# One sequence per core through attention and two feed-forward passes: later constants and stores first in the projection, reciprocals and transfers moved in the attention

## The chip, the cores and the metric

One Trainium2 chip, eight cores. Each core runs the same program on its own data and never talks to another. The metric is the device time of the slowest core in microseconds (us).

## The reference, cut to what matters

```python
x = L0_attn_a_x                                   # (4, 2048, 256)
x = x + attn(_layernorm(x), W_q, W_k, W_v, W_o, b_o)   # 16 heads of 16, causal
x = x + ffn(_layernorm(x), ...)                   # 256 -> 1024, butterfly, gelu, butterfly, -> 256
x = x + mix(_layernorm(x), ...)                   # a decayed running sum, then r * ((mixed @ Wv) @ Wo)
x = x + ffn(_layernorm(x), ...)                   # the same weights again
```

Each core holds one sequence of 2048 rows (a sequence is shared by two cores, each of which writes half of its rows). All operands are float32; to keep its precision, the kernel splits many of them into a high and a low part and multiplies three of the four products. The butterflies are folded into two matrices on the chip while the attention starts.

## The kernel before, in words

The program has three blocks, one after the other. At a block's end all five engines meet: none starts the next block before the last of them, the issuing of DMAs by SyncE (SP) included, is through with its own list.

**Projection** (`project_phase`). Four blocks of 512 rows, j = 0 to 3. For each, VectorE (DVE) takes the statistics and normalises, GpSimd (POOL) makes the inverse deviation, TensorE (PE) turns the rows (L539) and makes q and k (L554) and v (L563), ScalarE (ACT) and DVE take q and k out of PSUM in a high and a low part (L513, L441). SP stores these parts to DRAM (`store`, L355), and later `first_unit` (L594) loads them back in the layout of the attention, twelve transfers for each block of rows (`operand_load`, L588, 64 KB each); `first_loaded[j]` counts them. Between this work stands work on the butterfly weights: POOL's `low_paths` (L405, six operations for each of two matrices), ACT's `first_products` (L263) and DVE's `second_products` (L273). After its last product PE runs GAP_FILL products on a tile of zeros (L580): fills, whose result nobody reads.

**Attention** (`attention_phase`). Four units of four heads. A unit has N = 68 steps. In a step s of unit u PE makes two banks of scores (L1013), ACT takes their exponential (L989), PE multiplies them with the values (L1075), and ahead of that, by LEAD = 44 steps, PE makes unscaled scores once more (L1047) in which DVE looks for the maximum of each row (the peak, L854, L857, L861). Two pairs of PSUM banks serve the peaks, so PE can't start the peak after next while DVE has not read one. The first 44 peaks of unit 0 come before any score: the lead, steps -44 to -1. In the lead PE also composes the butterfly matrices at fixed steps (`matrices`, from steps -41, -28, -24, -22 and -8, a piece at each step), and each lead step has fills, LEAD_WARM: one, or two where a whole 128x512 peak stands in a step without such a piece.

The order of all this is a table of steps (`Steps.plan`). Each of the four groups of 512 queries g ends at a tile c (4, 17, 38, 67). At c + 4 ACT copies the result (L995), at c + 5 SP stores it (`ctx`, L757) and spreads its row sums over the partitions (`sums`, L760), and at c + 16 DVE takes their reciprocal (L938) and SP stores it (`inv`, L766). For group 3 these steps fall into the next unit (c + 5 = step 4, c + 16 = step 15). In steps 1 to 12 of a unit SP also loads the next unit's operands, 256 KB a step.

In the last unit, from step 24 on, no peaks are left. From there SP fetches what the passes need (`fetch_for_passes`, from step FETCH = 24, one item a step), and block 0 of the passes is prepared in between: POOL scales its sums by the reciprocals (L1965), DVE splits W_o (L870) and the scaled sums (L875, L877), PE multiplies them at steps 38 to 41 (L1104), then come sum, statistics, normalised rows and, at steps 52 and 53, their transposition (L1114).

**Passes** (`block_passes`): four first and two second feed-forward blocks. The change leaves them alone.

Of the kernel before, what the change touches and what calls it, by code (L numbers as in the profile page):

```python
# [12 lines left out]
P = 128  # L13
# [6 lines left out]
CT = D // P  # L20
# [7 lines left out]
GAP_FILL = 20  # L28
LEAD_WARM = (0,), (0, 1)
# [33 lines left out]
class Steps:  # L63
# [14 lines left out]
    def __init__(self):  # L78
# [7 lines left out]
        for g in range(GROUPS):  # L86
# [25 lines left out]
            self.add("inv_store", c + 16, (g,))  # L112
# [178 lines left out]
def project_phase(nc, k, w):  # L291

    with ExitStack() as ctx:  # L293
# [23 lines left out]
        paths_loaded = sem("a_paths_loaded")  # L317
# [16 lines left out]
        def _(sp):  # L334
# [4 lines left out]
            def late_inputs():  # L339

                for i in range(2):
                    sp.dma_start(k.paths[:, i], w.path_weights[:, i]).then_inc(paths_loaded, 16)
                for dst, i in ((k.row_bias[:, 0], 0), (k.row_bias[:, 1], 1), (k.bias_rest, 2)):
                    sp.dma_start(dst, w.rows[0, i].unsqueeze(0).broadcast_to([P, D])).then_inc(rows_loaded, 16)
# [20 lines left out]
            def body(b, j):  # L365
                if not (b == BATCH - 1 and j >= BPS - 2):
                    load(b, j + 2) if j + 2 < BPS else load(b + 1, j + 2 - BPS)
                if (b, j) == (0, 0):
                    late_inputs()
# [11 lines left out]
        def _(pool):  # L381
# [14 lines left out]
            def low_paths(which):  # L396

                for m in range(1, LOW):
                    here = k.paths[:, which, :, path_columns(m)].rearrange("p t (r j) -> p t r j", r=2)
                    before = k.paths[:, which, :, path_columns(m - 1)]  # L400
                    if m == 1:
                        pool.wait_ge(paths_loaded, 2 * 16)
# [14 lines left out]
            def body(b, j):  # L417
# [4 lines left out]
                if j < 2:  # L422
                    low_paths(j)
# [58 lines left out]
        def _(act):  # L482
# [21 lines left out]
            def body(b, j):  # L504
# [16 lines left out]
                if j < HIGH:  # L521
                    act.wait_ge(k.small_loaded, 3 * 16)
                    if j == 0:
                        late_inputs()
# [69 lines left out]
def first_unit(k, sp, j):  # L594

    sp.wait_ge(k.parts_stored[j % 2], 16 * 2 * CT * (j // 2 + 1))
    apart(sp)
    for i in range(ST.PIECES):
        operand_load(k, sp, 0, 0, i, j)
# [9 lines left out]
def attention_phase(nc, k, w):  # L609


    with ExitStack() as ctx:  # L612
# [48 lines left out]
        FETCH = 24  # L661
# [4 lines left out]
        FIRST_TURN = 52  # L666
# [33 lines left out]
        def _(sp):  # L700
            for j in range(BPS - 2, BPS):
                first_unit(k, sp, j)
# [3 lines left out]
            def fetch_for_passes(i):  # L706
                if i == 0:
                    sp.wait_ge(values_ready, UNITS)
                    for z in range(2):
# [4 lines left out]
                elif i == 1:  # L714
                    sp.dma_start(k.wo_raw[:], w.W_o.rearrange("(t p) n -> p t n", p=P)).then_inc(k.wo_loaded, 16)
                elif i == 2:
                    sp.dma_start(k.x_all[:, 0], k.x_tiles[0]).then_inc(k.x_zero, 16)
                elif i < 7:
                    if i == 3:
                        sp.wait_ge(k.matrix_stored, 16 * 2)  # L720
                    dram, raw = k.pieces[i - 3][:2]
                    sp.dma_start(raw, dram).then_inc(k.weights_loaded[i - 3], 16)
                elif i == 7:
                    sp.wait_ge(ctx_stored[1], 16 * ((G // 2) * (UNITS - 1) + 1))
                    k.load_sums(sp, 1)
                else:
                    sp.dma_start(k.x_all[:, i - 7], k.x_tiles[i - 7]).then_inc(k.x_first, 16)
                if i == 7 + NBLK - 1:
# [4 lines left out]
            def step(u, z, s, before, after):  # L733
# [33 lines left out]
                if u == UNITS - 1 and FETCH <= s < FETCH + 7 + NBLK:  # L767
                    fetch_for_passes(s - FETCH)
# [9 lines left out]
        def _(pool):  # L778
# [21 lines left out]
            def first_block(s):  # L800
                if s == FETCH + 4:
                    k.normalise(pool, 0)
                elif s == FETCH + 8:
                    k.add_bias(pool, 0)
                elif s == 46:
# [40 lines left out]
        def _(dve):  # L846
# [18 lines left out]
            def first_block(s):  # L865

                if s == FETCH + 9:
# [5 lines left out]
                elif s == FETCH + 10:  # L873
# [5 lines left out]
                elif s in (FETCH + 12, FETCH + 14, FETCH + 16, FETCH + 18):  # L879
                    i = (s - FETCH - 12) // 2  # L880
# [6 lines left out]
                elif s == 44:  # L887
# [12 lines left out]
                elif s == 48:  # L900
# [6 lines left out]
                elif s == FIRST_TURN + 2:  # L907
# [36 lines left out]
        def _(act):  # L944

            def matrices():

                act.activation(k.decay[:, 0], k.channel[:, 0], ACT.Exp).then_inc(decay_step, 1)
# [5 lines left out]
                act.wait_ge(up_copied, HT)  # L954
                for m in range(HIGH):
# [43 lines left out]
        def _(pe):  # L999
# [96 lines left out]
            def first_block(s):  # L1096
                if 38 <= s < 38 + TT:
                    a = s - 38
# [1024 lines left out]
```

## Time and profile before

| | |
|---|---|
| median of 3 runs | 732.11 us (748.08, 728.7, 732.11) |
| the profiled execution, own time | 723.2 us |
| its slowest core, span | 720.4 us (the eight cores: 712.1 to 720.4) |
| PE busy | 647.3 us, 90% |
| DVE busy | 542.9 us, 75% |
| ACT busy | 433.9 us, 60% |
| POOL busy | 170.2 us, 24% |

The span in 40 slices of 18 us, busy tenths, with the granted TensorE clock in tenths of 2.4 GHz:

```profile
PE   1789798899999999999999999879899799897987
DVE  4795499988999989999998999291076787766632
PEclk9889799999999999999999999979899999998989
```

The projection lasts from 0 to 76.8 us, the lead from there to about 139, the four units to 511, the passes to the end. Since PE is busy nearly everywhere, the slices where it isn't (the fifth, and the one at 470 us) and where its clock is lower are the places to look at.

### The profile page before, as it was taken

How to read it: one execution, taken by the hardware profiler on the slowest of the kernel's cores; microseconds unless marked ns; L12 is line 12 of the kernel's file. 1: busy time of each engine (PE TensorE's matmuls, PEld its weight loads, DVE VectorE, ACT ScalarE, POOL GpSimd, SP SyncE). 2: the span in 40 equal slices, each digit the busy share in tenths (PEclk: the TensorE clock that was granted, in tenths of full speed). 3: DMA queues.
4: the chain of work that ended last, by engine and by line, in shares of the span. 5: the costliest groups of instructions: out<-in, count | busy, mean ns of one | idle time of the engine just before them, and what ended most of it. 6: DMA issues, size and time to landing. Idle time of an engine off the chain costs nothing. (4 is left out here: it accounts for less than half of the span.)

```text
span 720.4 us, 13085 instructions; the slowest of 8 cores (712.1 to 720.4 us)
## 1 busy us (share of the span) xinstructions
PE 647.3 (90%) x4964; PEld 380.6 (53%) x4964; DVE 542.9 (75%) x735; ACT 433.9 (60%) x815; POOL 170.2 (24%) x328
## 2 busy tenths in 40 slices
PE   1789798899999999999999999879899799897987
PEld 1677343434434444344444444233588788686957
DVE  4795499988999989999998999291076787766632
ACT  2554148377788877888878888849536151633141
POOL 1450134211202222013121031270632322202020
PEclk9889799999999999999999999979899999998989
DMA  6959811192000840007400000660110000000000
GB/s 192 292 183 202 205 42 59 21 200 48 3 17 3 135 91 4 17 2 123 102 4 19 1 18 32 172 186 25 55 56 24 1 0 1 1 1 0 1 30 29
DMA packets 26214, 46.76 MB, mean 65 GB/s; under 512 B 7272, under 2 KB 13544, under 8 KB 24488
## 3 DMA queue, kind: packets, MB, share of 16 engines
q1 hardware_dynamic: 25288, 42.99, 24.6%
q10 hardware_dynamic: 864, 2.95, 1.3%
q8 instruction: 39, 0.64, 0.4%
q14 instruction: 23, 0.19, 0.1%
HBM read 29.54 MB, written 15.86 MB: 63 GB/s over the span
## 5 line engine op out<-in xcount | busy, mean ns | idle before, releaser
L989 ACT ACTIVATE prob<-p_score 128x512 f32<-128x512 f32 x510 | 277.1, 611 | 74.0 <-PE p_score L1013 65.5
L854 DVE TENSOR_REDUCE part_max<-p_peak 128x2 f32<-128x1024 f32 x224 | 267.5, 1216 | 27.3 <-PE p_peak L1047 25.0
L1047 PE MATMUL p_peak<-k_op,q_op 48*128 48x512 f32 (+3 forms) x640 | 195.6, 424 | 0.0
L1013 PE MATMUL p_score<-q_op,k_op 50*128 50x512 f32 (+3 forms) x601 | 189.4, 408 | 3.6 <-DVE part_max L854 1.5
L1075 PE MATMUL p_out<-prob,v_op 128*32 128x256 f32 (+3 forms) x2008 | 166.7, 410 | 0.9 <-ACT o_t L995 0.4
L1013 PEld LDWEIGHTS p_score<-q_op,k_op 50*128 50x128 f32 x601 | 87.6, 186 | 97.0 <-DVE part_max L854 49.9
L796 POOL TENSOR_SCALAR_AFFINE_SELECT prob<-prob 128x256 f32<-128x256 f32 (+1 forms) x112 | 52.0, 481 | 193.0 <-ACT prob L989 193.0
L1047 PEld LDWEIGHTS p_peak<-k_op,q_op 48*128 48x128 f32 x640 | 88.0, 187 | 14.2 <-issue 13.8
L1075 PEld LDWEIGHTS p_out<-prob,v_op 128*32 128x32 f32 x2008 | 41.3, 108 | 75.2 <-issue 39.3
L1758 PE MATMUL d_h<-x_t,up_half 128*128 128x512 f32 x288 | 74.4, 418 | 4.8 <-PEq L612 2.7
L1771 PE MATMUL d_y<-down_half,d_hidden 128*128 128x256 f32 x576 | 75.3, 292 | 3.6 <-DVE d_hidden L1497 3.6
L1771 PEld LDWEIGHTS d_y<-down_half,d_hidden 128*128 128x128 f32 x576 | 73.2, 199 | 4.8 <-DVE d_hidden L1497 4.6
L1497 DVE TENSOR_TENSOR d_hidden<-d_gelu,d_hidden 128x512 fp32r<-128x512 f32 x48 | 33.3, 702 | 47.0 <-ACT d_hidden L1659 46.6
L1758 PEld LDWEIGHTS d_h<-x_t,up_half 128*128 128x128 f32 x288 | 57.9, 205 | 18.4 <-issue 3.2
L1655 ACT ACTIVATE d_gelu<-d_h,hidden_bias 128x512 f32<-128x512 f32 x48 | 33.1, 689 | 34.4 <-PE d_h L1758 34.1
L857 DVE TENSOR_REDUCE part_max<-p_peak 128x8 f32<-128x1024 f32 x32 | 39.2, 1224 | 14.6 <-PE p_peak L1047 14.4
L1617 ACT ACTIVATE x_t<-d_turn 128x512 fp32r<-128x512 f32 x10 | 5.4, 595 | 66.0 <-PE d_turn L1706 66.0
L580 PE MATMUL p_peak<-idle 128*128 128x512 bf16 x70 | 25.3, 399 | 9.9 <-PEq L293 6.2
L1979 POOL TENSOR_SCALAR d_var_eps<-d_mean_var 128x4 f32<-128x4 f32 x10 | 2.3, 228 | 126.5 <-DVE d_mean_var L1399 122.2
L554 PE MATMUL a_qk<-a_xt,w_half 128*128 128x512 f32 x96 | 28.1, 458 | 2.1 <-DVE a_xt L448 2.1
L1039 PE MATMUL p_peak<-above,pick 128*128 128x256 bf16 (+1 forms) x160 | 28.6, 262 | 0.0
L554 PEld LDWEIGHTS a_qk<-a_xt,w_half 128*128 128x128 f32 x96 | 21.6, 230 | 7.5 <-issue 2.5
(169 smaller groups left out, 677.1 us busy)
## 6 DMA issues: line engine op xcount, KB each, us to landing
q_op<-q_parts SPq DMA_DIRECT2D x18, 256.0 KB, 8.6
k_op<-k_parts SPq DMA_DIRECT2D x18, 256.0 KB, 8.6
q_parts<-a_parts SPq DMA_DIRECT2D x8, 512.0 KB, 6.4
k_parts<-a_parts SPq DMA_DIRECT2D x8, 512.0 KB, 10.0
ctx<-o_t SPq DMA_DIRECT2D x16, 256.0 KB, 2.0
x_early<-in_x SPq DMA_DIRECT2D x4, 512.0 KB, 7.8
num<-ctx SPq DMA_DIRECT2D x16, 128.0 KB
inv_rows<-inv SPq DMA_DIRECT2D x16, 128.0 KB
```

Of the source, the lines that this page charges most:

```text
L554: ins = pe.matmul(p_qk[:, m], w_half[l][:, c, m * P:(m + 1) * P], xt[r][:, z, c], start=(c == 0 and l + r == 0), stop=(c == CT - 1 and l = ...
L796: ins = pool.affine_select(out=part, in_=part, compare_op=ALU.is_ge, fill=0.0, base=0, pattern=[[0, part.shape[1]], [1, P]], channel_multi ...
L854: dve.tensor_reduce(part_max[:, g, 2 * p:2 * p + 2, at], tile, AX.X, ALU.max)\
L857: dve.tensor_reduce(part_max[:, g, 2 * p:2 * p + 2, SLOTS - 1:SLOTS + 3], tile.rearrange("p b (x w) -> p b x w", w=P), AX.X, ALU.max)\
L989: act.activation(prob[:, i % ST.PBUF, par, :], bank_of(u, z, s, par), ACT.Exp, scale=SCALE)\
L1013: return pe.matmul(out[:, at:at + n], k_op[z][half(par, ROWS), p, kb * P:(kb + 1) * P], q_op[z][half(par, ROWS), p, q0:q0 + n], start=True ...
L1047: return pe.matmul(bank[:, at:at + n], q_op[y][half(par, PROD), p, q0:q0 + P], k_op[y][half(par, PROD), p, key:key + n], start=start, stop ...
L1075: return pe.matmul(p_o[32 * h:32 * h + 2 * HD, q0:q0 + n], v_op[y][:, kb, h, :], prob[:, slot, h % 2, at:at + n], start=start, stop=stop, ...
L1497: dve.tensor_tensor(hidden[1][:, m], gelu[:, m % RAW], hidden[0][:, m], ALU.subtract)\
L1655: act.activation(gelu[:, m % RAW], p_h[:, m % 2], ACT.Gelu, bias=k.hidden_bias[:, m:m + 1]).then_inc(gelu_done, 1)
L1758: ins = pe.matmul(p_h[:, m % 2], k.up_half[l][:, c, m * P:(m + 1) * P], x_t[r][:, c], start=(c == 0 and l + r == 0), stop=(c == CT - 1 and ...
L1771: ins = pe.matmul(p_y[:, a], hidden[l][:, m, a * P:(a + 1) * P], k.down_half[r][:, m], start=(m == 0 and l + r == 0), stop=(m == HT - 1 an ...
```

## The change

It has six parts.

1. In the projection the loads of the path weights, of three bias rows and of ACT's late inputs come one or two blocks of rows later, and POOL's `low_paths` moves from blocks 0 and 1 to blocks 2 and 3.
2. SP issues the loads of block 0's operands only after the store of block 1, and the loads of blocks 1 to 3 not before the attention's own list. So its stores of blocks 2 and 3 follow one another. In the attention SP issues the q half of these loads and ACT the k half, six for each block and queue, ahead of ACT's first activations (block 3's after its eighth copy).
3. GAP_FILL is 24 instead of 20, and LEAD_WARM gives each lead step one fill more.
4. The reciprocal of the sums and its store come at c + 9 instead of c + 16, for every group of every unit.
5. In the last unit the transfers for the passes go by step: W_o, block 0 and the four pieces of weights at steps 2 to 7, blocks 1 to 3 at 8 to 10, sums and reciprocals of block 0 at 13 and 15, of block 1 at 24 and 30.
6. The preparation of block 0 is spread from step 20 on: PE's products with W_o at 28 to 31, the transposition at 44 and 45, POOL's and DVE's parts between.

```diff
-GAP_FILL = 20
-LEAD_WARM = (0,), (0, 1)
+GAP_FILL = 24
+LEAD_WARM = (0, 1), (0, 1, 0)
...
-            self.add("inv_store", c + 16, (g,))
+            self.add("inv_store", c + 9, (g,))
...
-                if j >= 2:
-                    first_unit(k, sp, j - 2)
+                if j == 2:
+                    for i in range(2):
+                        first_unit(k, sp, 0, i)
...
-                if j < 2:
-                    low_paths(j)
+                if j >= 2:
+                    low_paths(j - 2)
...
-def first_unit(k, sp, j):
+def first_unit(k, eng, j, which):
...
-    for i in range(ST.PIECES):
-        operand_load(k, sp, 0, 0, i, j)
+    for i in range(which, ST.PIECES, 2):
+        operand_load(k, eng, 0, 0, i, j)
...
-            for j in range(BPS - 2, BPS):
-                first_unit(k, sp, j)
+            for j in range(1, BPS):
+                first_unit(k, sp, j, 0)
...
+                elif s == 13:
                     for z in range(2):
                         sp.wait_ge(ctx_stored[z], 16 * ((G // 2) * (UNITS - 1) + (z == 0)))
+                    k.load_sums(sp, 0)
+                elif s == 15:
+                    for z in range(2):
                         sp.wait_ge(inv_stored[z], 16 * ((G // 2) * (UNITS - 1) + (z == 0)))
-                    k.load_sums(sp, 0)
                     k.load_inverse(sp, 0)
...
-                if 38 <= s < 38 + TT:
-                    a = s - 38
+                if 28 <= s < 28 + TT:
+                    a = s - 28
```

SP's list at the end of the projection and into the attention (L355 and L356 are the stores, L588 and L589 the loads of unit 0's operands q_op_53 and k_op_55; the branch rows are the block's end). Before, twelve loads stand between the last two stores:

```order
L355 DMA k_parts<-a_parts 128x2x512 x2
L588 DMA q_op_53<-q_parts 16x2x512
L588 DMA k_op_55<-k_parts 16x2x512
...
L355 DMA q_parts<-a_parts 128x2x512 x2
L355 DMA k_parts<-a_parts 128x2x512 x2
L293 UNCONDITIONAL_BRANCH
L699 UNCONDITIONAL_BRANCH
```

Now:

```order
L589 DMA q_op_53<-q_parts 16x2x512 x6
L589 DMA k_op_55<-k_parts 16x2x512 x6
L356 DMA q_parts<-a_parts 128x2x512 x2
L356 DMA k_parts<-a_parts 128x2x512 x2
...
L293 UNCONDITIONAL_BRANCH
L700 UNCONDITIONAL_BRANCH
L589 DMA q_op_53<-q_parts 16x2x512 x18
```

The loads of block 1 have moved behind the block's end, and half of all later ones to ACT.

DVE's list in unit 0, from the last peak search of the lead's transposes (L930, now L934) on; L938, now L942, is the reciprocal. Before:

```order
L930 STREAM_TRANSPOSE shift_turned<-shift_cols 32x32 x4
L854 TENSOR_REDUCE part_max<-p_peak 128x2 x22
L938 RECIPROCAL inv_sums<-sums 128x16
L857 TENSOR_REDUCE part_max<-p_peak 128x2x4 x2
L861 TENSOR_REDUCE part_max<-p_peak 128x2x2x2
```

Now:

```order
L934 STREAM_TRANSPOSE shift_turned<-shift_cols 32x32 x4
L858 TENSOR_REDUCE part_max<-p_peak 128x2 x15
L942 RECIPROCAL inv_sums<-sums 128x16
L858 TENSOR_REDUCE part_max<-p_peak 128x2 x7
L861 TENSOR_REDUCE part_max<-p_peak 128x2x4 x2
```

The reciprocal of group 0 stands seven peaks earlier in DVE's list.

## Rows read from the trace of the kernel before

**Rows 1.** Timeline, projection's end: start us, length us, engine, line, [idle before <- releaser].

```profile
66.13 4.49 PE L580 MATMUL a_turn<-idle 128*128 128x512 bf16 x20
74.04 2.32 SPq L355 DMA_DIRECT2D k_parts<-a_parts  x2
76.81 0.58 PE L580 MATMUL p_peak<-idle 128*128 128x512 bf16 x1 [6.18 <-PEq L293]
```

**Rows 2.** Timeline of 46 to 64 us: POOL, PE and DVE in the projection.

```profile
46.46 5.97 POOL L405 TENSOR_TENSOR paths<-paths 128x32 f32<-128x32 f32 x6
46.93 1.10 PE L539 MATMUL a_turn<-ident,a_xn 128*128 128x128 f32 x8 [2.27 <-DVE a_xn L1940]
47.79 7.29 PE L554 MATMUL a_qk<-a_xt,w_half 128*128 128x512 f32 x24
47.99 7.18 DVE L273 SCALAR_TENSOR_TENSOR up_x<-down_x,high_w,up_matrix 128x256 f32<-128x256 f32 x8
57.79 5.63 PE L554 MATMUL a_qk<-a_xt,w_half 128*128 128x512 f32 x24
60.09 3.26 DVE L273 SCALAR_TENSOR_TENSOR down_x<-up_x,high_w,up_matrix 128x256 f32<-128x256 f32 x8 [1.33 <-ACT up_matrix L263]
```

**Rows 3.** Windows: stretch, length, busy PE, PEld, DVE, ACT, POOL, granted clock, DMA share, GB/s.

```profile
48.00:50.00 2.00, 2.00 (x7) 1.56 (x6) 2.00 (x3) 2.00 (x5) 1.84 (x3) 0.56 0.52 180
78.00:80.00 2.00, 2.00 (x8) 0.70 (x7) 1.37 (x2) 0.00 (x0) 0.00 (x0) 0.50 1.28 103
474.00:478.00 4.00, 4.00 (x18) 1.84 (x16) 3.93 (x5) 1.08 (x2) 4.00 (x5) 0.50 0.94 229
```

**Rows 4.** Timeline of PE in the lead: the fills that open single steps.

```profile
85.41 0.56 PE L580 MATMUL p_peak<-idle 128*128 128x512 bf16 x1
110.29 0.38 PE L580 MATMUL p_peak<-idle 128*128 128x512 bf16 x1
111.56 0.38 PE L580 MATMUL p_peak<-idle 128*128 128x512 bf16 x1
```

**Rows 5.** Tile o_t: landing of ctx issued at 154.37, 246.65, 339.12, 171.19 us.

```profile
DMA to landing us min/median/max: 8.6/8.6/8.6
DMA to landing us min/median/max: 9.8/9.8/9.8
DMA to landing us min/median/max: 8.7/8.7/8.7
DMA to landing us min/median/max: 2.0/2.0/2.0
```

**Rows 6.** Timeline of DVE around group 0 of units 0, 1, 2.

```profile
153.97 12.17 DVE L854 TENSOR_REDUCE part_max<-p_peak 128x2 f32<-128x1024 f32 x10 [0.55 <-PE p_peak L1047]
249.86 4.93 DVE L854 TENSOR_REDUCE part_max<-p_peak 128x2 f32<-128x1024 f32 x4
337.48 9.84 DVE L854 TENSOR_REDUCE part_max<-p_peak 128x2 f32<-128x1024 f32 x8 [0.46 <-PE p_peak L1047]
```

**Rows 7.** Timeline of the last unit from step 24 on.

```profile
449.85 2.55 SPq L1949 DMA_DIRECT2D num<-ctx  x4
451.38 0.29 DVE L921 TENSOR_REDUCE neg_max<-part_max 128x16 f32<-128x128 f32 x1
465.12 2.34 POOL L1965 TENSOR_TENSOR num<-num,inv_rows 128x1024 f32<-128x1024 f32 x1 [11.64 <-DMA inv_rows<-inv]
468.79 1.21 DVE L875 CAST first_context<-num 128x1024 fp32r<-128x1024 f32 x1
470.03 1.63 DVE L877 TENSOR_TENSOR first_context<-num,first_context 128x1024 fp32r<-128x1024 f32 x1
471.81 1.41 PE L1104 MATMUL p_peak<-wo_half,first_context 128*128 128x256 f32 x5 [7.05 <-DVE first_context L877]
```

More of the change, by code:

```diff
@@ L316, in project_phase @@
         rows_added = sem("a_rows_added")
-        paths_loaded = sem("a_paths_loaded")
+        paths_loaded = [sem(f"a_paths_loaded{i}") for i in range(2)]
         path_step = sem("a_path_step")
@@ L337, in _, with late_inputs @@
             sp.dma_start(x_in[:, 1], x_tiles[1]).then_inc(x_loaded[1], 16)
[L339 to L344, printed above, removed]
+            def late_inputs(j):
+                if 1 <= j < 3:
+                    sp.dma_start(k.paths[:, j - 1], w.path_weights[:, j - 1]).then_inc(paths_loaded[j - 1], 16)
+                if j == 1:
+                    for dst, i in ((k.row_bias[:, 0], 0), (k.row_bias[:, 1], 1), (k.bias_rest, 2)):
+                        sp.dma_start(dst, w.rows[0, i].unsqueeze(0).broadcast_to([P, D])).then_inc(rows_loaded, 16)
             def store(b, j):
@@ L401, in low_paths @@
                     if m == 1:
-                        pool.wait_ge(paths_loaded, 2 * 16)
+                        pool.wait_ge(paths_loaded[which], 16)
                     else:
@@ L591, in operand_load @@
         .then_inc(k.loaded[z] if j is None else k.first_loaded[j], 16)
-def first_unit(k, sp, j):
-    sp.wait_ge(k.parts_stored[j % 2], 16 * 2 * CT * (j // 2 + 1))
-    apart(sp)
-    for i in range(ST.PIECES):
-        operand_load(k, sp, 0, 0, i, j)
+def first_unit(k, eng, j, which):
+    eng.wait_ge(k.parts_stored[j % 2], 16 * 2 * CT * (j // 2 + 1))
+    apart(eng)
+    for i in range(which, ST.PIECES, 2):
+        operand_load(k, eng, 0, 0, i, j)
 def ones_rows(k, sp, z):
@@ L665, in attention_phase @@
         DOWN_STORE, UP_STORE = -24, 2
-        FIRST_TURN = 52
+        FIRST_TURN = 44
+        CONVERT = 27, 29, 34, 36
         def units(eng, step):
@@ L700, in _, with fetch_for_passes @@
         def _(sp):
-            for j in range(BPS - 2, BPS):
-                first_unit(k, sp, j)
+            for j in range(1, BPS):
+                first_unit(k, sp, j, 0)
             for z in range(2):
                 ones_rows(k, sp, z)
-            def fetch_for_passes(i):
-                if i == 0:
+            def fetch_for_passes(s):
+                if s == 2:
                     sp.wait_ge(values_ready, UNITS)
+                    sp.dma_start(k.wo_raw[:], w.W_o.rearrange("(t p) n -> p t n", p=P)).then_inc(k.wo_loaded, 16)
+                elif s == 3:
+                    sp.dma_start(k.x_all[:, 0], k.x_tiles[0]).then_inc(k.x_zero, 16)
+                elif 4 <= s < 8:
+                    if s == 4:
+                        sp.wait_ge(k.matrix_stored, 16 * 2)
+                    dram, raw = k.pieces[s - 4][:2]
+                    sp.dma_start(raw, dram).then_inc(k.weights_loaded[s - 4], 16)
+                elif 8 <= s < 7 + NBLK:
+                    sp.dma_start(k.x_all[:, s - 7], k.x_tiles[s - 7]).then_inc(k.x_first, 16)
+                elif s == 13:
@@ L724, in fetch_for_passes @@
                     sp.wait_ge(ctx_stored[1], 16 * ((G // 2) * (UNITS - 1) + 1))
                     k.load_sums(sp, 1)
-                else:
-                    sp.dma_start(k.x_all[:, i - 7], k.x_tiles[i - 7]).then_inc(k.x_first, 16)
-                if i == 7 + NBLK - 1:
+                elif s == 30:
                     sp.wait_ge(k.scaled, 1)
@@ L766, in step @@
                     sp.dma_start(k.inv[v, g], inv_sums[:, g % 2]).then_inc(inv_stored[g % 2], 16)
-                if u == UNITS - 1 and FETCH <= s < FETCH + 7 + NBLK:
-                    fetch_for_passes(s - FETCH)
+                if u == UNITS - 1:
+                    fetch_for_passes(s)
                 if u == 0 and s == DOWN_STORE:
@@ L800, in first_block @@
             def first_block(s):
-                if s == FETCH + 4:
+                if s == 20:
                     k.normalise(pool, 0)
-                elif s == FETCH + 8:
+                elif s == 22:
                     k.add_bias(pool, 0)
-                elif s == 46:
+                elif s == 39:
                     k.inverse_std(pool, 1, 0)
@@ L946, in matrices @@
             def matrices():
+                for j in range(1, BPS - 1):
+                    first_unit(k, act, j, 1)
                 act.activation(k.decay[:, 0], k.channel[:, 0], ACT.Exp).then_inc(decay_step, 1)
@@ L954, in matrices @@
                 act.wait_ge(up_copied, HT)
+                first_unit(k, act, BPS - 1, 1)
                 for m in range(HIGH):
```

31 lines of the change are left out of this document (10 added, 21 removed).

## The prediction, made before the change was run

> **What bounds the kernel now.** I read the page first, then the timeline of the stretches that the change touches, then the landings of the transfers. TensorE (PE) is busy for 90% of the span, so what the change can win lies in the few places where PE stands still or runs at a lower granted clock, and what it can lose lies nearly everywhere else: an instruction more on PE, or a wait of an engine that PE waits for, is paid in full. Five things are to be seen in the rows.
>
> First, PE is through with the projection's fills at 70.62 (66.13 + 4.49), and starts the attention at 76.81, after 6.18 us of idling [rows 1]. The block's end waits for SP, whose last two stores are issued from 74.04 to 76.36.
>
> Second, POOL's path products take 46.46 to 52.43, and DVE's second products beside them take 7.18 us for eight against 3.26 us for eight alone [rows 2]. PE waits 2.27 us for DVE's rows at 46.93, and the next 24 q and k products take 7.29 us against 5.63 us for the same 24 a block later.
>
> Third, the clock. Behind the 2.27 us the granted clock is 0.56, behind the idle time at the projection's end 0.50 (that is 1.2 GHz, full being 2.4), and behind the last unit's stall of 7.05 us again 0.50, at 474 to 478 [rows 3, 7].
>
> Fourth, ctx of group 0, which SP issues one step behind the copy and among 256 KB a step of operand loads, lands after 8.6, 9.8 and 8.7 us in units 0, 1 and 2; ctx of a group without such loads beside it after 2.0 us [rows 5]. The sums follow it on the same queue.
>
> Fifth, in the last unit PE stands from 464.75 to 471.81, for a chain of transfer, POOL and DVE [rows 7].
>
> **Projection.** The last stores no longer stand behind twelve loads, so SP is done before PE, and PE's own list sets the end. How early is that? The gap of 2.27 us goes, but POOL's products now stand beside DVE's second products of the next block. By [rows 2] DVE gets through hardly any of these while POOL works: 7.18 us, less 3.26 us alone, is 3.9 us out of the 4.4 in which both ran (47.99 to 52.43). I estimate POOL to be through at about 55.6 and the last 24 q and k products to start at 57.6, as good as before (57.79). PE comes to them after some 4 us of waiting, so I charge them the slow price: 7.29 - 5.63 = 1.7. From there to the fills it was 66.13 - 57.79 = 8.3; 24 fills cost 24 x 4.49/20 = 5.4; the block's end 76.81 - 76.36 = 0.4. The attention starts at 57.6 + 8.3 + 1.7 + 5.4 + 0.4 = 73.4 instead of 76.8: **-3.4**. Bounds: -7.5 if DVE isn't held (the block then starts 2.3 earlier and has neither 1.7 nor as long a cover), -2 if it is held 1.4 longer.
>
> **The lead's clock.** PE had idled 6.18 us and its first four steps took 76.81 to 85.41, 8.6 us, at clock 0.50 [rows 1, 3, 4]. A fill took 0.58 there and 0.38 later. With 0.4 us of idling ahead of them these steps should cost 8.6 x 0.38/0.58 = 5.6: **-3.0**. The other bound is 0: the loads of block 1, now issued only after the block's end, six by SP and six by ACT, are wanted at about 81. Their issue is some 3.6 us long and a landing beside others takes 8.6 [rows 5], so they come at 80 to 86. I take no wait, and keep 3 us for the range. The Trainium skill ("DMA: Bandwidth & Descriptors", section "Issuing engines are not separate DMA queues") says that two issuing engines save only the time of the issuing and share the same 16 engines; if so, halving the list between SP and ACT brings these loads in no faster than the bytes allow, which speaks for the later end.
>
> **The extra fills of the lead.** Two neighbouring steps that PE bounds lie 111.56 - 110.29 = 1.27 us apart, more than DVE's 12.17/10 = 1.22 for a peak [rows 4, 6]. One more fill costs them 4.49/20 = 0.22. I count 22 such steps: 4.9. In the other 22 DVE is slower than PE, and the fill falls for the most part into PE's waiting: 1.4 for all of them. Half a microsecond is given back where ACT or POOL held PE up: **+5.8**. Bounds 3 and 9.7 (44 x 0.22).
>
> **Reciprocals at c + 9.** This is the largest term. SP issues the ctx of group 0 at 154.37, 246.65, 339.12; plus 8.6, 9.8, 8.7 it lands at 163.0, 256.5, 347.8 [rows 5]. DVE, from the order shown, now comes to the reciprocal after step 13 of the unit (15 peaks instead of 22). It took a peak every 1.22, and was at that place at 153.97 + 5 x 1.22 = 160.0 in unit 0, at about 252.3 in unit 1 (two of the four peaks from 249.86) and 344.9 in unit 2 (six of eight from 337.48) [rows 6]. So DVE waits 3.0, 4.2 and 2.9 us, a little of it already for the group 3 of the unit before, whose step is now 8. Queued behind the waiting reciprocal are the peaks, and PE has two pairs of banks for them, so PE stands after one or two steps. DVE is the slower of the two in this stretch (0.46 and 0.55 us of waiting for PE in ten peaks [rows 6]), so little of this is made good: **+10.0** for the three units. Bounds: 0, if sums land as in the quiet stretch (2.0), and 14 if they land one step later in each. The Trainium skill ("DMA: Bandwidth & Descriptors", section "Queues, rings and completion order") says that an increment of a semaphore lands only after every earlier write of that engine, on all its queues. That is a rule against this part of the change: a small store issued among the loads is as late as they are, and the 8.6 to 9.8 agree with it.
>
> **The clock behind these stalls.** PE's idle time of 2.27 us was followed by products that cost 1.66 more [rows 2, 3]. With two or three stalls of that kind I take 2.5 x 1.66 = **+4.0**. Bounds 0, and 10 if each goes as the one at 471.8 did.
>
> **Last unit.** The stall of 7.05 us came from num: issued at 449.85, ended by POOL's wait at 465.12 (15.3 later), POOL 2.34, DVE until 471.66 (the last piece 1.63), PE at 471.81 [rows 7]. The fourteen steps between 451.38 (step 24) and the stall at 464.75 (step 38) are 0.96 us each; those before step 24 some 1.37 ((511 - 139)/272, from the stages' bounds). Now num is issued at step 13 to 15, not before 451.4 - 9 x 1.37 = 439. Taking the same 15.3, POOL has it at 454.3 and is through at 456.6; DVE's two operations of 1.21 and 1.63 end at 459.5 [rows 7]. PE wants it at step 28, four steps of 0.96 after 451.38, so at 455.2. It stalls 4.3 us instead of 7.05 and again loses clock. The difference of 2.8 and some 1.2 of clock, as the stall is the shorter, give **-4.0**. Bounds: -7 if the transfers land in half the time, +1 if num lands 3 us later. The rest of the preparation is spread over steps in which DVE has no peaks left; if this cover fails, the transposition at 44 waits, for at most the 2 us between it and the statistics.
>
> **The sum.** -3.4 - 3.0 + 5.8 + 10.0 + 4.0 - 4.0 = **+9.4** on the profiled execution's own 723.2, that is 732.6. The profiled execution is below the runs shown: of the three, the two lower ones are 728.7 and 732.11, 730.4 between them. On this the forecast is **739.8 us**; on the median of 732.11 it would be 741.5.
>
> **Rivals.** (A) The reciprocals don't wait. For it: ctx lands in 2.0 us when the queue is quiet, and the profile shows the landing of ctx, not of the sums themselves, which may come sooner; against it: three of three landings in the loads' steps at 8.6 and more [rows 5]. The two terms of 10.0 and 4.0 go: 739.8 - 14.0 = 725.8, and 721.7 if DVE isn't held in the projection either. (B) Slower by over 2%: TensorE's clock stays low behind each stall, as behind the one at 471.8, where 474 to 478 was still at 0.50 [rows 3]. Each stall then costs 3 us of clock and not 1.7, three of them 9 instead of 4, and the units' second stall (groups 3 and 0 apart) as much again; with 3 us of waiting for block 1's loads it comes to 739.8 + 5 + 4.5 + 3 = 752.3. It decides as soon as more than three stalls pass the length at which the clock falls. (C) The last unit's part doesn't do what it says: the sums of the early transfers land so late, behind the transfers of weights and rows in steps 2 to 10, that PE stands at step 28 as long as it did at 38. Then -4.0 is 0, and a wait in the spread steps doesn't matter: 743.8.
>
> **How the numbers follow.** The forecast has a chance of 0.45, its own range 732 to 748; A 0.25 (717 to 731), B 0.20 (745 to 760), C 0.10 (736 to 748). Measurements of this kernel can tell about 2% from no change, here 14.6 us: faster than 717.5 or slower than 746.7. Faster by that needs all of A and the projection's 7.5 as well: 0.06. Slower is nearly all of B and the upper end of the forecast: 0.21. Between them 0.73. Range: 719 to 756, which leaves out the lowest part of A and the upper part of B.
>
> **What the changed profile would show.** Projection: PE idles under 1 us at the block's end, the attention starts at 73 to 74, its first fills take 0.38 and not 0.58; and PE waits about 4 us for DVE ahead of the last q and k products. Lead: steps 1.49 apart where they were 1.27. Units: in each of units 0 to 2 the reciprocal is preceded by 3 to 4 us of DVE waiting for sums, PE idles with DVE's peaks as releaser, and the slices there show a clock under 9; unit 3 has no such wait, as no loads run in it beyond those for the passes. Last unit: a stall of 4 to 5 us at step 28, at 455, in place of the 7.05. The prediction is wrong if the landings of the sums shrink under 5 us with the new order, if PE runs on behind DVE's wait because it has slack that these rows don't show, or if the clock doesn't fall behind stalls of 3 us.

## The result, and the profile after

The changed kernel takes 748.83 us, the median of five runs (745.53 to 756.1), against 732.11 before (728.7 to 748.08). Paired with the kernel before, the ratio is 1.038, 95% interval 1.031 to 1.046: it is slower by some 28 us. In some executions, whatever the kernel, two or more cores are granted less clock for a while (here 0.81 on cores 0 and 1 from 21 to 230 us, and on 2 and 3 from 659 us on); the ratio leaves out the executions that this made much longer, the medians, only 16.7 us apart, don't, and below the other cores are read, with their numbers. The forecast was slower by 9.4 us, 739.8. The direction was right, the size was not.

The cores of the profiled execution, after:

```profile
core 0: 754.4 us, clock 0.908
core 1: 744.9 us, clock 0.916
core 2: 737.2 us, clock 0.943
core 3: 735.6 us, clock 0.940
core 4: 732.6 us, clock 0.958
core 5: 744.0 us, clock 0.945
core 6: 734.0 us, clock 0.953
core 7: 743.5 us, clock 0.950
```

Every core is slower than the slowest before (712.1 to 720.4) and every clock lower (0.962 to 0.973 before). This table splits it. A stage goes from DVE's first peak of one stage to that of the next, read from the instruction starts of each core and averaged over the eight:

| stage | before, us | after, us | difference | forecast |
|---|---|---|---|---|
| projection, to the first peak | 77.1 | 73.9 | -3.2 | -3.4 |
| lead | 61.4 | 70.9 | +9.5 | +2.8 |
| unit 0 | 94.9 | 101.1 | +6.2 | |
| unit 1 | 92.5 | 100.5 | +8.0 | |
| unit 2 | 92.5 | 100.3 | +7.8 | |
| the three units together | 279.9 | 301.9 | +22.0 | +14.0 |
| last unit, 24 steps | 30.6 | 31.3 | +0.7 | 0 |
| from step 24 to the end | 266.4 | 262.8 | -3.6 | -4.0 |
| sum | 715.4 | 740.8 | +25.4 | +9.4 |

Without cores 0 and 1 the lead is 69.6 (+8.2) and the three units 300.9 (+21.0), so the picture stays. Two terms of the forecast failed, lead and units. The slices of the page, of core 0, the slowest, answer to those shown before: busy tenths and granted clock.

```profile
PE   2898899999999989999999999989898889898988
DVE  4775486878889976999759899873057768856732
PEclk9787788888889997999969999999999989999989
```

PE is as busy as before while DVE is less so in the units. Of the clock, the eights up to the twelfth slice are the 0.81 just named; the 7 and the 6 in the units, at 280 and 380 us, are low clock behind the stalls that follow here.

**Units.** DVE's and PE's timeline of core 7 around group 0 of units 0 and 1 (start, length, engine, line, [idle before <- releaser]; the row at 261.95 is group 3 of unit 0, whose step lies in unit 1), where [rows 6] had DVE reading peak after peak:

```profile
159.13 5.88 DVE L858 TENSOR_REDUCE part_max<-p_peak 128x2 f32<-128x1024 f32 x5 [0.55 <-PE p_peak L1054]
168.51 0.25 DVE L942 RECIPROCAL inv_sums<-sums 128x16 f32<-128x16 f32 x1 [3.50 <-DMA sums<-o_t]
261.95 0.25 DVE L942 RECIPROCAL inv_sums<-sums 128x16 f32<-128x16 f32 x1 [1.65 <-DMA sums<-o_t]
270.80 0.25 DVE L942 RECIPROCAL inv_sums<-sums 128x16 f32<-128x16 f32 x1 [2.95 <-DMA sums<-o_t]
```

```profile
169.90 0.44 PE L1020 MATMUL p_score<-q_op,k_op 50*128 50x384 f32 x1 [3.09 <-DVE part_max L858]
170.83 1.08 PE L1082 MATMUL p_out<-prob,v_op 128*32 128x256 f32 x8
```

And what follows, as windows (length, busy PE, PEld, DVE, ACT, POOL, granted clock, DMA share, GB/s), the first ahead of the stall:

```profile
143.00:165.00 22.00, 20.90 (x164) 8.05 (x166) 18.68 (x20) 15.83 (x30) 4.19 (x9) 1.00 0.78 162
170.00:184.00 14.00, 14.00 (x88) 5.85 (x92) 7.13 (x7) 6.07 (x12) 1.40 (x3) 0.51 0.01 1
184.00:245.00 61.00, 60.24 (x594) 25.73 (x588) 55.88 (x63) 48.96 (x91) 8.24 (x32) 1.00 0.04 11
```

The sums were issued at 160.10 and DVE had them at 168.5, 8.4 us later: what [rows 5] let expect of the ctx ahead of them (8.6 to 9.8). DVE waits 3.50, PE behind it 3.09. Then PE works without a break for 14 us at 1.2 GHz: 88 products, where in the kernel before core 7 made 154 in the 15 us from 160, at full clock. The mean of DVE's waits for sums in the three units is 9.6 us a core (4.6 to 13.0), the 10.0 of the forecast. The rest of the 22.0, 12.4, is the clock: on average a unit had some 10 us at 1.2 GHz, and before it had none.

Unit 0 has one such stall, units 1 and 2 have two. In unit 0 cores 3 and 4 waited 0.3 and 1.4 us, lost no clock and took 94.8 and 95.8 us. Cores 2, 5, 6 and 7 waited 2.2 to 3.5 us and took 101.0 to 103.8: in the mean 7.9 more than before, for 3.1 of waiting. So one stall is enough for the low clock.

**Lead.** PE of core 5, and of core 3, at the first step that needs block 1:

```profile
73.11 0.59 PE L581 MATMUL p_peak<-idle 128*128 128x512 bf16 x2 [0.33 <-PEq L293]
80.83 0.59 PE L581 MATMUL p_peak<-idle 128*128 128x512 bf16 x2
85.66 0.79 PE L1054 MATMUL p_peak<-k_op,q_op 48*128 48x512 f32 x2 [4.23 <-DMA k_op<-k_parts]
85.00 0.49 PE L1054 MATMUL p_peak<-k_op,q_op 48*128 48x512 f32 x2 [1.75 <-DMA k_op<-k_parts]
```

Windows of core 5 and, last, of core 3 behind these waits:

```profile
85.50:95.50 10.00, 9.85 (x22) 4.19 (x23) 4.68 (x5) 1.16 (x3) 1.25 (x6) 0.50 0.37 90
85.00:95.00 10.00, 9.79 (x40) 4.19 (x40) 8.59 (x12) 1.93 (x5) 1.26 (x6) 1.00 0.48 107
```

The 6.18 us of idling of [rows 1] have become 0.33, and two fills take 0.59, at full clock, as forecast. But five steps later PE waits for block 1's k operands, on all eight cores, 1.0 to 4.2 us. After 4.23 us of it the clock is 0.50 and ten microseconds hold 22 products; after 1.75 us on core 3 it stays at 1.00 and they hold 40. So the low clock didn't go: it moved behind the wait for the loads that the change had moved.

**Projection and last unit.** Core 5, to set beside [rows 2], and core 7, beside [rows 7]:

```profile
46.36 9.09 DVE L273 SCALAR_TENSOR_TENSOR up_x<-down_x,high_w,up_matrix 128x256 f32<-128x256 f32 x8 [2.62 <-ACT up_matrix L263]
48.95 6.21 POOL L406 TENSOR_TENSOR paths<-paths 128x32 f32<-128x32 f32 x6
57.39 4.81 PE L555 MATMUL a_qk<-a_xt,w_half 128*128 128x512 f32 x13 [4.22 <-DVE a_parts L442]
67.43 5.35 PE L581 MATMUL a_turn<-idle 128*128 128x512 bf16 x24
```

```profile
469.59 0.25 DVE L942 RECIPROCAL inv_sums<-sums 128x16 f32<-128x16 f32 x1 [1.98 <-DMA sums<-o_t]
484.03 2.83 POOL L1972 TENSOR_TENSOR num<-num,inv_rows 128x1024 f32<-128x1024 f32 x1 [9.38 <-DMA inv_rows<-inv]
489.91 0.94 PE L1111 MATMUL p_peak<-wo_half,first_context 128*128 128x256 f32 x6 [3.04 <-DVE first_context L881]
```

POOL's products hold DVE's second products till 55.45, PE waits 4.22 us and starts at 57.39. That is the forecast's 55.6, "some 4 us" and 57.6. In the last unit PE stands 3.0 to 3.9 us at step 28 (forecast 4.3, before 7.05). Missed there: the reciprocal at step 13 waits too (1.98), since transfers for the passes are under way: ctx of this group lands 4.8 to 7.1 us after its issue, where it was 2.0 before.

### The profile page after: what moved, and what is told of

It reads as the page before. It is cut to its first block and busy times, and to the rows that moved or that the text cites. A ratio compares the mean times of both kernels' runs of the same rounds, so it can differ in the third digit from the quotient of the medians.

```text
span 754.4 us, 13184 instructions; the slowest of 8 cores (732.6 to 754.4 us)
## 1 busy us (share of the span) xinstructions
PE 687.1 (91%) x5012; PEld 397.2 (53%) x5012; DVE 537.7 (71%) x735; ACT 433.7 (57%) x815; POOL 166.8 (22%) x328
## 5 line engine op out<-in xcount | busy, mean ns | idle before, releaser
L1054 PE MATMUL p_peak<-k_op,q_op 48*128 48x512 f32 (+3 forms) x640 | 205.4, 443 | 2.8 <-DMA k_op<-k_parts 2.8
L1020 PE MATMUL p_score<-q_op,k_op 50*128 50x512 f32 (+3 forms) x601 | 198.4, 424 | 10.2 <-DVE part_max L858 8.5
L1082 PE MATMUL p_out<-prob,v_op 128*32 128x256 f32 (+3 forms) x2008 | 175.4, 429 | 0.4 <-POOL prob L800 0.4
L1020 PEld LDWEIGHTS p_score<-q_op,k_op 50*128 50x128 f32 x601 | 92.7, 196 | 109.0 <-DVE part_max L858 54.7
L1054 PEld LDWEIGHTS p_peak<-k_op,q_op 48*128 48x128 f32 x640 | 93.0, 198 | 21.2 <-issue 14.7
L800 POOL TENSOR_SCALAR_AFFINE_SELECT prob<-prob 128x256 f32<-128x256 f32 (+1 forms) x112 | 48.1, 446 | 221.0 <-ACT prob L996 221.0
L1765 PE MATMUL d_h<-x_t,up_half 128*128 128x512 f32 x288 | 73.3, 414 | 4.8 <-PEq L613 2.7
L581 PE MATMUL p_peak<-idle 128*128 128x512 bf16 x114 | 39.7, 440 | 0.9 <-DVE part_max L858 0.3
L555 PE MATMUL a_qk<-a_xt,w_half 128*128 128x512 f32 x96 | 30.3, 487 | 4.6 <-DVE a_parts L442 2.5
L555 PEld LDWEIGHTS a_qk<-a_xt,w_half 128*128 128x128 f32 x96 | 23.5, 250 | 10.2 <-DVE a_xt L449 2.7
## 6 DMA issues: line engine op xcount, KB each, us to landing
k_parts<-a_parts SPq DMA_DIRECT2D x8, 512.0 KB, 10.2
```

Of the source, the lines that this page charges most:

```text
L555: ins = pe.matmul(p_qk[:, m], w_half[l][:, c, m * P:(m + 1) * P], xt[r][:, z, c], start=(c == 0 and l + r == 0), stop=(c == CT - 1 and l = ...
L581: return pe.matmul(out, k.idle[:, 0:P], k.idle[:, P:P + BLK], start=True, stop=True, skip_group_check=True)
L800: ins = pool.affine_select(out=part, in_=part, compare_op=ALU.is_ge, fill=0.0, base=0, pattern=[[0, part.shape[1]], [1, P]], channel_multi ...
L1020: return pe.matmul(out[:, at:at + n], k_op[z][half(par, ROWS), p, kb * P:(kb + 1) * P], q_op[z][half(par, ROWS), p, q0:q0 + n], start=True ...
L1054: return pe.matmul(bank[:, at:at + n], q_op[y][half(par, PROD), p, q0:q0 + P], k_op[y][half(par, PROD), p, key:key + n], start=start, stop ...
L1082: return pe.matmul(p_o[32 * h:32 * h + 2 * HD, q0:q0 + n], v_op[y][:, kb, h, :], prob[:, slot, h % 2, at:at + n], start=start, stop=stop, ...
```

## The experiments

Each kernel ran beside the kernel before on the same chip, whose median went from 732 to 737 between calls; times are to be read against that.

**Reciprocals back at c + 16** (units 0 to 2; those that the last unit needs early stay).

```diff
             self.add("inv_store", c + 9, (g, True))
+            self.add("inv_store", c + 16, (g, False))
...
-                    if (v, g) == LAST_GROUP:
+                    if (v, g) == LAST_GROUP or early != ((v, g) >= (UNITS - 2, G - 1)):
```

> The changed kernel, with the reciprocals of units 0, 1 and 2 back at c + 16 (the last group of unit 2 and those of unit 3 stay at c + 9, as the last unit needs them). Theory 1 (DVE waits for sums, PE stands behind it, and the clock stays low for 7 to 14 us after): the three units return from 101, 100.5 and 100.3 us to 95, 92.5 and 92.5, so 22 us go, 727 us. Rival (the units are longer by the clock alone, whatever started it, such as the lead's higher load): the stalls go but the clock stays low, no more than 6 us go, 743.

738.83 us (before beside it 735.54). On cores 4 to 7 the units took 94.9, 92.5 and 92.5 us, with no low clock at all. Theory 1 holds, the rival falls: nothing else of the change keeps the clock down in the units. The total is 12 us above the 727 expected and decides nothing: on cores 0 and 1 unit 0 took 100.6 us though DVE never waited for sums.

**The reciprocals alone, on the kernel before.**

```diff
-            self.add("inv_store", c + 16, (g,))
+            self.add("inv_store", c + 9, (g,))
```

> The kernel before with the reciprocals at c + 9 and nothing else. Theory 1: every unit from 0 to 2 gets longer by 6 to 8 us, 20 to 22 us in all, 752 us. Rival (the stalls only cost so much together with the other parts): under 10 us, 740.

754.98 us, ratio 1.021 [1.009, 1.034]. The units took 101.4, 100.1 and 99.8 us, 21.4 more than before; the lead took 1.6 more and nothing else moved by over 0.6. One line is worth the whole of that term.

**Is it the stall or the clock?** Twelve fills at step 15, where PE would stand:

```diff
+                for v, y, j in peaks:
+                    if u < UNITS - 1 and s == 15:
+                        wait(pe, peak_taken, N * v + j - 1)
+                        for i in range(12):
+                            warm(k, pe, p_m[:, j % 2 * 2 + i % 2])
```

> The changed kernel with twelve fills (2.7 us of products on zeros) at step 15 of units 0 to 2, where PE would otherwise stand for DVE. DVE's wait for the sums stays as it is. Theory 1 with the clock as its larger part (6 of 7.5 us a unit): PE's idle time turns into fills, the clock stays at 1.0, and each unit gets 4 to 6 us shorter, in all 12 to 18 us, 733 us. Rival (the stall itself is what costs): no gain, or 2 us worse a unit where the stall was shorter than the fills.

Core 7 in unit 1: DVE, PE, and the window behind the fills.

```profile
264.18 0.25 DVE L942 RECIPROCAL inv_sums<-sums 128x16 f32<-128x16 f32 x1 [2.90 <-DMA sums<-o_t]
261.71 2.76 PE L581 MATMUL p_peak<-idle 128*128 128x512 bf16 x12
264.40:280.00 15.60, 15.60 (x160) 7.40 (x160) 13.80 (x14) 12.13 (x23) 2.46 (x7) 1.00 0.14 31
```

DVE waits as long as ever (2.90), PE makes products on zeros meanwhile, and the clock stays at 1.00. The units took 99.4, 97.7 and 97.2 us, 294.3 together against 301.9; where no low clock was left at all, units 1 and 2 took some 96.3 (95.6 to 97.1). So of 7.9 us in such a unit about 3.8 are the stall and 4.1 the clock. The gain is 7.6 us of the 12 to 18 expected, mainly because the expectation took the clock for 6 us of 7.5 and the stall for the rest, while each is about half; besides, five cores still fell to the low clock in one unit each. The time of the slowest core, 748.79 with a ratio of 1.015 [0.992, 1.038], tells nothing for certain.

**Why are the sums late?** First on another queue: ACT issues them behind its own copy.

```diff
-                    sp.dma_start(sums[:, g % 2], o_t[HD::2 * HD, g % 2]).then_inc(sums_spread[g % 2], 16)
...
+                    act.dma_start(sums[:, g % 2], o_t[HD::2 * HD, g % 2]).then_inc(sums_spread[g % 2], 16)
```

> The changed kernel (reciprocals at c + 9 everywhere), but ACT issues the small transfer of the sums, behind its own copy, on a queue that no operand loads use at that time; ctx stays on SP's. Theory A (the sums are late because the 16 DMA engines are busy with the loads, whoever issues): they land as late, DVE waits 3 to 4 us in units 0 to 2 as before, 748 us. Theory B (they are late for standing behind the loads and ctx in SP's own list and queue): they land in 2 to 4 us, the stalls and the low clock go, the units take 95, 92.5 and 92.5, 727 us.

740.82 us, ratio 1.018 [1.003, 1.034]. Group 0's sums of unit 1 on core 0 were issued at 256.5 and DVE, which waited for them, had them at 263.6: 7.1 us on a queue of their own. The mean of the waits was 7.5 us a core instead of 9.6, so theory A is nearer. Yet the three units took 292.8 instead of 301.9: 2.1 us less waiting gave 9 us, because more stalls stayed without low clock behind them (10 of the 24 units, eight cores with three each, had none, against 4 in the changed kernel). This is why a sum of "waits plus a fixed price for the clock" went wrong.

Then without the bytes: units 2 and 3 load no operands of their own, and so compute on those of units 0 and 1.

```diff
                 for v, rel, i in ST.due("load", s, u, False, after):
+                    if v > 1:
+                        continue
...
-                elif j == 0:
+                elif j == 0 and v == 1:
```

> The changed kernel without the operand loads of units 2 and 3 (those that stand in steps 1 to 12 of units 1 and 2; these units then work on the operands of units 0 and 1, so part of the computation is left out). Theory A (the sums are late for the loads' bytes on the DMA engines): in units 1 and 2 the sums land in some 2 us, DVE doesn't wait, both take 92.5 us, while unit 0, which keeps its loads, takes 101: 732 us. Theory B (the sums are late for other reasons, such as SP's waits for the copy of group 0): units 1 and 2 stay at 97 to 100 us.

Core 7, unit 1, the same place as above:

```profile
269.99 0.24 DVE L943 RECIPROCAL inv_sums<-sums 128x16 f32<-128x16 f32 x1
270.15 6.21 DVE L859 TENSOR_REDUCE part_max<-p_peak 128x2 f32<-128x1024 f32 x5
```

No wait, and ctx of this group landed after 2.1 us (mean of eight cores; 7.1 in the changed kernel). Units 1 and 2 took 92.3 to 92.5 us on all eight cores, with the reciprocals at c + 9; unit 0, which kept its loads, took 100.8. The time was 734.87 us, ratio 1.002 [0.994, 1.009], near the 732 expected. So the operand loads make the sums late; and as a queue of their own took away only a fifth of the waiting, it is for the most part the loads' traffic, and not the place of the sums in SP's list. The Trainium skill ("DMA: Bandwidth & Descriptors", section "Queues, rings and completion order") has an increment land only behind every earlier write of its DMA engine, over all the queues of that engine; the 7.1 us on ACT's own queue and the absence of any wait without the loads agree with it.

**The lead.** Fewer fills, in the changed kernel:

```diff
-GAP_FILL = 24
-LEAD_WARM = (0, 1), (0, 1, 0)
+GAP_FILL = 20
+LEAD_WARM = (0,), (0, 1)
```

> The changed kernel with the fills of before (20 and one or two in a lead step). The lead took 70.9 us on the mean core against 61.4 before. Theory (fills 7 to 8 us of it, the rest the wait for block 1's loads and the low clock behind it): the lead gets 8 us shorter, the projection 0.9, 740 us. Rival (the fills keep the clock up and pay for themselves): under 4 us shorter.

Not so: 758.65 us, the lead 74.1 us in the mean, 65.4 to 81.4 on single cores, and a mean of 17 us given up to low clock where the changed kernel gave up 6. (That sum is the length of each stretch times what its clock lacks of full.) On cores 2 to 5 alone the lead took 70.7 us, in the changed kernel 69.6. So fewer fills gave nothing; how much they cost is open. And more fills on the kernel before:

```diff
-GAP_FILL = 20
-LEAD_WARM = (0,), (0, 1)
+GAP_FILL = 24
+LEAD_WARM = (0, 1), (0, 1, 0)
```

> The kernel before with the more fills and nothing else. Its PE still stands 6 us at the projection's end. Theory (7 to 8 us for the fills of the lead): lead 68 to 69 us instead of 61.4, 740 us. Rival (the extra fills shorten the low clock, 3.8 us of loss, and cost 4): 736.

The lead took 67.5 us instead of 61.4, +6.1 where the forecast had +5.8, and the total ratio was 0.999 [0.994, 1.003], 730.76 us. So the fills' term was right, and 3.4 of the lead's 9.5 (2.1 without cores 0 and 1) come from the loads, where the forecast had -3.0.

**The last unit alone,** on the kernel before (the change's hunks from `fetch_for_passes` on, and the early reciprocals for it).

```diff
-        FETCH = 24
-        FIRST_TURN = 52
+        FIRST_TURN = 44
+        CONVERT = 27, 29, 34, 36
```

> The kernel before with the parts of the last unit alone (transfers by step, preparation spread, reciprocals of the last group of unit 2 and of unit 3 at c + 9). Theory: the stretch from step 24 of unit 3 to the end gets 3.6 us shorter, the 24 steps before it up to 1 us longer, 730 us against 733. Rival: the stall moves into the steps before 24 in whole, no gain.

On cores 4 to 7 the stretch from step 24 took 262.4 to 263.3 us (before 266.9 in the mean of these cores) and the 24 steps 30.6 to 31.8 (30.6). The term of -4.0 is good for some 3. The median of 738.7 us, with executions from 719.86 to 774.07, decides nothing.

**Repairing the lead.** From here on the changed kernel has the reciprocals of units 0 to 2 back at c + 16. Now block 1's loads go where SP and ACT had nothing to issue: q between SP's last two stores, k at the end of ACT's list.

```diff
+                if j == 3:
+                    first_unit(k, sp, 1, 0)
...
             sequences(act, body)
+            first_unit(k, act, 1, 1)
```

> As the run with the reciprocals back at c + 16, and the loads of block 1's operands in the projection: SP issues the six of q between its stores of blocks 2 and 3, where it stood idle for 4 us, and ACT the six of k behind its last copy, beside PE's fills. Theory (the lead's wait for these loads, 3 to 7 us, and the low clock behind it cost 5 us of the lead, the fills the rest): the lead gets 4 to 6 us shorter than the 70.6 of that run, 733 us against its 738.8. Rival (the loads share the same engines with the last stores, the landing is as late): no gain.

729.8 us (before beside it 734.8). Three of eight cores had a lead of 63.9 us without any low clock, the others 69.7 to 75.5. Core 6 shows what can hold the others: POOL and DVE.

```profile
86.99 1.84 POOL L789 MEMSET v_op<- 128x1024 f32 x2 [30.04 <-DMA k_parts<-a_parts]
91.69 0.84 DVE L938 STREAM_TRANSPOSE shift_turned<-shift_cols 32x32 f32<-32x32 f32 x4 [4.57 <-POOL shift_cols L850]
```

The last stores, issued from 68.0 to 70.8, landed at 87.0, beside twelve further loads of ACT and most of twelve of SP. POOL's list begins the attention only when they have landed, DVE waits for POOL, and PE for DVE.

The same with the fills of before:

> The same with the fills of before. Fewer fills made the lead longer where PE waited for loads (74.1 us against 70.9, with more low clock); with no such wait, theory: the lead needs no extra fill, 60 us and not 65, 728 us in all. Rival (the fills keep up the clock in the lead even without a wait): no gain against the same kernel with more fills, or slower.

738.13 us; leads of 61.3 to 81.2 us. On cores 2 to 7 the mean lead was 67.5 us, and with the extra fills, on all but cores 2 and 3, 67.9: no gain from fewer fills.

**The candidate:** also blocks 2 and 3 and the operands' rows of ones are loaded by SP at steps -40, -32 and -30, held back by the count of peaks (blocks 2 and 3 aren't needed before steps -26 and -5).

```diff
+                if u == 0 and s in (-40, -32):
+                    sp.wait_ge(peak_ready, s + ST.LEAD)
+                    apart(sp)
+                    for i in range(2):
+                        first_unit(k, sp, 2 if s == -40 else 3, i)
+                if u == 0 and s in (-30, -29):
+                    ones_rows(k, sp, s + 30)
```

> Candidate: reciprocals of units 0 to 2 at c + 16; block 1's q loads between SP's stores of blocks 2 and 3, its k loads by ACT at the end of its projection list; the loads of blocks 2 and 3 by SP at lead steps -40 and -32 and the ones at -30, paced by the peaks, so that the last stores land before them. In the run with early loads for block 1, five of eight cores had a lead of 70 to 75 us and three of 63.9; on two of the slow ones the last stores landed 16 us after their issue, and POOL and then DVE waited for that. Theory: with nothing issued beside the stores all undisturbed cores have a lead near 64 and the median is 724. Rival: the loads then come too late for step -26 or -5, the lead stays at 69.

717.67 us, ratio 0.992 [0.985, 0.998]: faster than the kernel before by under 2%, and some 4% faster than the change. The lead took 63.9 to 64.1 us on seven cores and 67.7 on one; its mean of 64.4 is 3.0 more than before, where the forecast had +2.8 for fills and clock together. POOL of core 6, and the window of the whole lead on core 7:

```profile
79.11 1.84 POOL L791 MEMSET v_op<- 128x1024 f32 x2 [26.26 <-DMA k_parts<-a_parts]
75.00:140.00 65.00, 62.18 (x300) 28.64 (x299) 56.10 (x60) 29.38 (x70) 22.12 (x34) 1.00 0.24 73
```

With the fills of before:

> The same with the fills of before. On the kernel before, the extra fills alone cost 6 us of the lead and left the time of the slowest core as it was. Theory: the lead of undisturbed cores is 59 to 60 us, 5 us shorter than with the extra fills, if no low clock follows; the slowest core gains as much, 720. Rival (fewer fills, more often low clock in the lead, and on it into unit 0): no gain against the candidate.

727.53 us, ratio 1.004 [0.996, 1.011]. Leads of 60.2 to 81.4 us, mean 68.4 against 64.4. The window of 70 to 150 us on core 6:

```profile
70.00:150.00 80.00, 75.85 (x246) 32.27 (x246) 54.53 (x59) 28.68 (x68) 22.07 (x34) 0.64 0.19 50
```

One gap of 2.39 us at 82.5 and the clock was low from 83.9 to 141.9, all through the lead, whereas core 5 of the changed kernel, with its extra fills, came back after ten microseconds. Here the rival won: the shortest lead is 60.2 us with few fills and 63.9 with many, and still the mean is 4.0 shorter with many, as the clock stays up.

With the projection's constants and path products back at blocks 0 and 1:

> The candidate with the constants and POOL's path products where they were before (blocks 0 and 1). Theory (prediction's working: moving them takes the 2.27 us gap away and puts DVE's wait, and the low clock, one block later, so it comes to the same): the attention starts within 0.5 us of the candidate's. Rival (the move is what made the projection shorter): it starts 2 us or more later.

718.03 us; the attention starts at 73.0 us in the mean, the candidate's at 73.3. The move of `low_paths` does nothing, as the forecast's working had it.

**The last unit's early reciprocals** at c + 11 (first diff), and with it the rows for blocks 1 to 3 behind the sums (second, which has both):

```diff
-            self.add("inv_store", c + 9, (g, True))
+            self.add("inv_store", c + 11, (g, True))
...
-                elif 8 <= s < 7 + NBLK:
+                elif 16 <= s < 15 + NBLK:
```

> The candidate with the reciprocals of unit 3 (and of the last group of unit 2) at c + 11 instead of c + 9, so at step 15, just ahead of where their transfers are issued. In the candidate the 24 steps of unit 3 took 30.6 to 37.9 us, 32.4 in the mean, with low clock on the worst cores. Theory: the sums have 2 steps more to land, the 24 steps take 30.6 to 31 on all cores, and the last chain starts no later than before: 1 to 2 us faster, 716 us. Rival: the inverses come 2 steps later and the stall at step 28 grows by as much, no gain.

> The same, and the transfers of rows for blocks 1 to 3 at steps 16 to 18 instead of 8 to 10, behind the sums and inverses of block 0. Theory: 1.5 MB less stand ahead of them, the stall at step 28 (0 to 4 us) shrinks by 1 to 2 us, 715 us. Rival: they then collide with the spread preparation of block 0 or block 1's sums at step 24, no gain.

The 24 steps took 30.6 or 30.7 us on every core in both, as expected. But PE then stood 5.4 to 8.8 us at step 28 in the first and 4.0 to 9.0 in the second, against 0.9 to 3.9 in the candidate, and the stretch from step 24 grew from 261.7 to 265.2 and 265.0. The totals, 729.35 and 726.55 beside a before of 736.65, are no better than the candidate's (ratio 0.992 [0.985, 0.998] for the first). Nor did moving the rows bring ctx of group 0 much sooner: it landed after 4.3 to 6.9 us, so the rows aren't the main part of what delays it. The rival held: here the wait at step 13 buys an earlier chain.

## Why the forecast was right in sign and wrong in size

- **Projection, -3.4:** measured -3.2. SP's stores no longer end it, POOL holds DVE, PE waits 4 us for it; each as worked out, and the run with the path products put back shows that their move is worth nothing.
- **Extra fills, +5.8:** measured +6.1 alone. But taken as a cost only; in the repaired kernel the mean lead was 4.0 us shorter with them, as the clock fell for much longer without them.
- **The lead's clock, -3.0, with no wait for block 1's loads:** this step failed. The working had the loads at 80 to 86 us against a need at 81 and then took no wait. PE had them at 81 to 89 us after waiting 1.0 to 4.2 us, and the low clock came back behind that wait. Fills apart, the lead got 3.4 longer instead of 3.0 shorter. With the loads moved out of the way, in the candidate, the lead's two terms come out as forecast (+3.0 against +2.8), so the loads are the whole of this miss.
- **Reciprocals at c + 9, +10.0:** right in mechanism, place and size (waits of 9.6 us; about 3.8 us of stall in a unit with two). Without the operand loads the wait is gone.
- **The clock behind the stalls, +4.0:** the mis-sized term. It was priced with the one short stall of the projection, 1.66 us for 24 products. In the units up to 24 us at half clock came with the stalls, and that cost 22.0 - 9.6 = 12.4 us, about 4 in each unit, in unit 0 with its one stall too. Rival B named this and the wait for block 1's loads, priced the clock at 9 to 13.5 and came to 752.3 against the measured 748.83; it had a chance of 0.20.
- **Last unit, -4.0:** measured -2.9 over the whole unit. The stall at step 28 is the shorter by what was worked out; the wait at step 13, which the forecast denied, took 0.7 back.

The measured ratio of 1.038 lies outside "within 2%", which had a chance of 0.73. That 748.83 lies within 9 us of the forecast's 739.8 is no merit of its sum, as the kernel before had been put at 730.4 for it. Of the three misses two (block 1's loads, step 13) are waits that were put at nothing although the working had a reason for them or didn't look, and one is a price carried over from another stage.

## What to carry to other kernels

A small transfer whose result is wanted early should not be issued among large ones: here it counted when the transfers around it were through far more than who issued it, so either the consumer stays late or the large loads are held back until something needs them. Where the tensor engine is busy throughout, price a new stall with the clock that follows it, and give that price a wide range: in unit 0 here it was nothing behind 1.4 us of DVE's waiting and in the mean more than the wait itself behind 2.2 to 3.5 us. And a wait that lies between its bounds should be charged at their middle, not at nothing.

## What the runs showed of the hardware that was not expected

Waits of nearly one length had very different prices. In the lead of the changed kernel PE waited 2.34, 2.42 and 2.82 us on cores 2, 7 and 6, and the clock was at 0.50 for 3.4, 10.2 and 3.4 us behind that; behind 1.75 us (core 3) it stayed at 1.00, while in unit 0 of core 2 it was at 0.50 for 10.2 us behind a stall of 1.81 us, and in a lead with few fills for 58 us behind one of 2.39. What sets the length the runs don't show. Turning a stall into products on zeros kept the clock and halved the stall's cost, though no work was done sooner. And DMA contention reached a chain that no operand was part of: on core 6 the last stores landed 16 us after their issue in one run, and 10 us after it once the loads beside them were held back.
